# Short side units nested in long ones in a hybrid Mamba and attention kernel on eight cores

### Which function is being tuned?

```python
x = x + L0_attn_a_ref(layernorm(x), ...)   # Mamba-2 block, x: (8, 4096, 1024)
x = x + L0_ffn_ref(layernorm(x), W_r, W_k, W_v, mu_r, mu_k)
x = x + L0_attn_b_ref(layernorm(x), ...)   # 16 heads of 64, RoPE, causal softmax
x = x + L0_ffn_ref(layernorm(x), W_r, W_k, W_v, mu_r, mu_k)

def L0_ffn_ref(x, ...):                    # the "mix"
    x_prev = x shifted by one token
    xr = mu_r * x + (1.0 - mu_r) * x_prev
    xk = mu_k * x + (1.0 - mu_k) * x_prev
    r = sigmoid(einsum('btc,dc->btd', xr, W_r))
    k = einsum('btc,dc->btd', xk, W_k)
    return r * einsum('btc,dc->btd', square(relu(k)), W_v)
```

### What was edited?

Three new things are in the order of the side units. Short units (T3, T2, PM) no longer take a turn of the banks of their own: one that is followed by a long unit is placed inside it, in the other bank, after its first matmuls (`dealt`, `nest`, `banks`). A block now opens with the eight K units of its first mix, four of them ahead of the projection P, and the Q/K/V units come after the eighth. QK and PM alternate instead of going in pairs. Layer-norm pieces are spread by `open_at`. Mix 14 moves from block 7 to the part behind the attention, so two mixes stand there and not one. On VectorE the second reciprocal and the normalisation of the last pair of a block come ahead of the side work.

```diff
-MIXES_AT = {5: [8], 6: [9, 10], 7: [11, 12, 13, 14], POST: [15]}
+LEAD = 4
+MIXES_AT = {5: [8], 6: [9, 10], 7: [11, 12, 13], POST: [14, 15]}
 PE_KINDS = ("T3", "QK", "PM", "V", "T2", "K", "R", "W", "P", "BR")
 ACT_KINDS = ("T3", "T2", "V", "R")
+SHORT = ("T3", "T2", "PM")
...
 def qkv_units(mg):
-    out = [("T3", mg, tt) for tt in range(4)]
-    for m in range(0, 16, 2):
-        out += [("QK", mg, m), ("QK", mg, m + 1), ("PM", mg, m), ("PM", mg, m + 1)]
-    return out + [("V", mg, half * 4 + tt) for half in range(2) for tt in range(4)]
+    out = [("QK", mg, 0)]
+    for m in range(1, 16):
+        out += [("PM", mg, m - 1), ("QK", mg, m)]
+    return out + [("PM", mg, 15)] + [("V", mg, half * 4 + tt) for half in range(2) for tt in range(4)]
...
         if blk == PRE:
             units += qkv_units(0) + [("BR", 0, 0), ("BR", 0, 1)]
         else:
-            units = (qkv_units(blk + 1) if blk + 1 < NMEGA else []) + units
+            if blk + 1 < NMEGA:
+                units[8:8] = qkv_units(blk + 1)
             if blk >= 1:
-                lead = 4 if blk + 1 < NMEGA else 2 if blk < POST else 0
-                units[lead:lead] = [("P", blk - 1, g) for g in range(8)]
+                units[LEAD:LEAD] = [("P", blk - 1, g) for g in range(8)]
         side += [(blk, u) for u in units]
     for blk in range(PRE, POST + 1):
         todo = []
-        if blk + 1 <= NMEGA - 1 and blk != PRE:
-            todo.append((("T3", blk + 1, 0), front("3", blk + 1), ("W", blk + 1, 7)))
-        for mi in mixes[blk]:
+        t3 = [("T3", blk + 1, tt) for tt in range(4)]
+        for i, mi in enumerate(mixes[blk]):
             todo.append((("K", mi, 0), front("2", mi) + [("T2", mi, tt) for tt in range(4)]
                          + [("MX", mi, cc) for cc in range(8)],
-                         ("P", mi - 8, 7) if mi >= 8 else None))
-        if blk == PRE:
-            todo.append((("T3", 0, 0), front("3", 0), ("W", 0, 7)))
-        for before, items, after in todo:
+                         ("P", mi - 8, 7) if mi >= 8 else None, 2 if blk == 0 else 1))
+        if blk == PRE or blk + 1 < NMEGA:
+            todo.append((("QK", blk + 1, 0), front("3", blk + 1) + t3, ("W", blk + 1, 7), 1))
+        for before, items, after, per in todo:
             flat = [u for _, u in side]
             at = flat.index(before)
             lo = flat.index(after) + 1 if after else 0
+            n = 0
             for item in reversed(items):
-                at = max(at - 1, lo)
-                while at > lo and side[at][1][0] not in PE_KINDS:
-                    at -= 1
+                if n % (per if item[0] == "MX" else 1) == 0:
+                    at = max(at - 1, lo)
+                    while at > lo and not open_at(side, at, item[0]):
+                        at -= 1
+                n += 1
                 side.insert(at, (side[at][0] if at < len(side) else blk, item))
     return side
+def open_at(side, at, kind):
+    if side[at][1][0] not in PE_KINDS:
+        return False
+    if kind not in SHORT:
+        return True
+    before = at - 1
+    while before >= 0 and side[before][1][0] not in PE_KINDS:
+        before -= 1
+    return side[at][1][0] not in SHORT and side[before][1][0] not in SHORT
...
+def within(short, unit):
+    kind, mg = unit[0], unit[1]
+    if short[0] == "PM":
+        return True
+    if short[0] == "T3":
+        return not (kind in ("QK", "V") and mg == short[1])
+    return not (kind in "KRW" and mg == short[1])
...
+def dealt(items):
+    out, nested, k = [], {}, 0
+    while k < len(items):
+        n, w = PARTS.get(items[k][0], (0, 0))
+        if n == 0:
+            k += 1
+            continue
+        nxt = k + 1
+        while nxt < len(items) and items[nxt][0] not in PE_KINDS:
+            nxt += 1
+        if items[k][0] in SHORT and nxt < len(items) and PARTS[items[nxt][0]][0] == 8 \
+                and within(items[k], items[nxt]):
+            nested[nxt] = k
+        else:
+            out += [(k, j, w) for j in range(n)]
+        k += 1
+    return out, nested
+def nest(rounds, nested):
+    for long, short in nested.items():
+        at = [r for r, mine in enumerate(rounds) if any(d[0] == long for d in mine)]
+        first = rounds[at[0]]
+        started = sum(d[0] == long for d in first)
+        if len(at) > 1 and started >= 5:
+            first.append((short, 0, 0))
+        elif len(at) > 1:
+            rounds[at[1]].insert(0, (short, 0, 0))
+        else:
+            i = [d[:2] for d in first].index((long, 4))
+            first.insert(i + 1, (short, 0, 0))
+    return rounds
...
-        ps = [i for i, u in enumerate(items) if u[0] == "P"]
+        deal, nested = dealt(items)
+        ps = [i for i, d in enumerate(deal) if items[d[0]][0] == "P"]
         p0, p1 = (ps[0], ps[-1] + 1) if ps else (0, 0)
         last = rounds - 2 // ROUND
-        n0, n1 = (4 // ROUND, (4 * qm + 2) // ROUND) if ps else (0, 0)
-        for lo, hi, s0, s1 in ((0, p0, 0, n0), (p0, p1, n0, n1), (p1, len(items), n1, last)):
-            total = sum(n * w for n, w in (PARTS.get(u[0], (0, 0)) for u in items[lo:hi]))
-            done, k, j = 0.0, lo, 0
+        n1 = (4 * qm + 2) // ROUND if ps else 0
+        n0 = min(3, n1 - 1) if ps else 0
+        dealing = []
+        for lo, hi, s0, s1 in ((0, p0, 0, n0), (p0, p1, n0, n1), (p1, len(deal), n1, last)):
+            total = sum(d[2] for d in deal[lo:hi])
+            done, i = 0.0, lo
             for r in range(s0, s1):
                 mine = []
...
+def banks():
+    at, before, bank, freed, open_ = 1, {}, {}, {}, None
+    for it, k0, k1 in PRE_PARTS + sum(SIDE_PARTS, []) + POST_PARTS:
+        if k0 == 0:
+            if open_ is None:
+                at = 1 - at
+                bank[it] = at
+            else:
+                bank[it] = 1 - bank[open_]
+            freed[it] = before.get(bank[it])
+            before[bank[it]] = it
+            if open_ is None and k1 < PARTS[it[0]][0]:
+                open_ = it
+        if it == open_ and k1 == PARTS[it[0]][0]:
+            open_ = None
+    return bank, freed
+BANK, FREED = banks()
...
-    u = UNIT[it]
-    if k0 == 0 and u >= 2:
-        before = UNITS[u - 2]
+    before = FREED[it]
+    if k0 == 0 and before is not None:
...
             dve_f_recip(c, e, pair - 1, 0)
+            if cc == 0:
+                dve_f_recip(c, e, pair - 1, 1)
+                dve_f_norm(c, e, pair - 1)
         for _, it in SIDE[at:SIDE_END[r]]:
             dve_f_side(c, e, it)
         at = SIDE_END[r]
-        if kt == 2 and pair > 0:
+        if kt == 2 and pair > 0 and cc > 0:
             dve_f_recip(c, e, pair - 1, 1)
             dve_f_norm(c, e, pair - 1)
     dve_f_copy(c, e, 8 * NMEGA - 1)
```

More of the change, by code:

```diff
@@ L1232, in share @@
     pre = at
+    lead = alone([u for _, u in SIDE[:pre]])
     for qm in range(NMEGA):
@@ L1239, in share @@
         base = at - len(items)
-        ps = [i for i, u in enumerate(items) if u[0] == "P"]
+        deal, nested = dealt(items)
+        ps = [i for i, d in enumerate(deal) if items[d[0]][0] == "P"]
         p0, p1 = (ps[0], ps[-1] + 1) if ps else (0, 0)
         last = rounds - 2 // ROUND
-        n0, n1 = (4 // ROUND, (4 * qm + 2) // ROUND) if ps else (0, 0)
-        for lo, hi, s0, s1 in ((0, p0, 0, n0), (p0, p1, n0, n1), (p1, len(items), n1, last)):
-            total = sum(n * w for n, w in (PARTS.get(u[0], (0, 0)) for u in items[lo:hi]))
-            done, k, j = 0.0, lo, 0
+        n1 = (4 * qm + 2) // ROUND if ps else 0
[4 more added lines that the diff above has]
+            done, i = 0.0, lo
             for r in range(s0, s1):
                 mine = []
[L1249 to L1263, removed]
+                while i < hi and (done < total * (r - s0 + 1) / (s1 - s0) - 1e-6 or r == s1 - 1):
+                    mine.append(deal[i])
+                    done += deal[i][2]
+                    i += 1
+                dealing.append(mine)
+        whole = set()
+        for mine in nest(dealing, nested):
+            whole |= {k for k, j, _ in mine if j == PARTS[items[k][0]][0] - 1}
+            k = 0
+            while k < len(items) and (k in whole or items[k][0] not in PE_KINDS):
+                k += 1
+            ends.append(base + k)
+            parts.append(merged(mine, items))
         for r in range(last, rounds):
@@ L1266, in share, with alone, merged @@
             parts.append([])
-    return pre, ends, parts
-SIDE_PRE, SIDE_END, SIDE_PARTS = share()
+    return pre, lead, ends, parts, alone([u for _, u in SIDE[at:]])
+def alone(items):
+    deal, nested = dealt(items)
+    return merged(nest([deal], nested)[0], items)
+def merged(deal, items):
+    out = []
+    for k, j, _ in deal:
+        if out and out[-1][0] == items[k] and out[-1][2] == j:
+            out[-1][2] += 1
+        else:
+            out.append([items[k], j, j + 1])
+    return out
+SIDE_PRE, PRE_PARTS, SIDE_END, SIDE_PARTS, POST_PARTS = share()
 def side_tables():
@@ L1306 @@
```

(18 more changed lines are left out.)

### Where does the old version spend its time?

How to read it: one execution, slowest core, us unless ns; L and a number is a source line. 1 busy time by engine, 2 the same in 40 slices (tenths; PEclk the granted TensorE clock), 3 DMA queues, 4 the chain that set the end, 5 groups by cost and what they waited for, 6 DMA issues and landing times.

```text
span 4322.0 us, 72483 instructions; the slowest of 8 cores (4285.9 to 4322.0 us)
## 1 busy us (share of the span) xinstructions
PE 3535.7 (82%) x21546; PEld 1526.6 (35%) x21546; DVE 2399.3 (56%) x3777; ACT 2263.6 (52%) x2978; POOL 298.2 (7%) x389
## 2 busy tenths in 40 slices
PE   3277888888888885778797988889889989999996
PEld 2233444444444442323232333333333333333332
DVE  4577585575665845656665555363464455535534
ACT  3255474474554721113253646667567767777761
POOL 0001010010110100011010001000000000000000
PEclk6588999999999998989898999999999999999997
DMA  5476233334332214544545454543444544544344
GB/s 144 149 245 177 87 99 109 95 98 100 100 111 87 69 48 152 181 155 138 175 138 181 131 183 118 181 130 132 173 149 152 183 135 155 182 162 179 131 143 151
DMA packets 210062, 606.10 MB, mean 140 GB/s; under 512 B 31328, under 2 KB 55008, under 8 KB 194656
## 3 DMA queue, kind: packets, MB, share of 16 engines
q1 hardware_dynamic: 167408, 441.67, 30.8%
q0 software_dynamic: 23856, 84.31, 6.7%
q10 hardware_dynamic: 18432, 75.51, 5.6%
HBM read 514.24 MB, written 119.01 MB: 147 GB/s over the span
## 4 chain that ended last, share of the span: by engine, by line
PE 43%; DVE 8%; issue 5%; ACT 3%; DMA 3%; DVEq 0%; ACTq 0%; SPq 0%; POOL 0%; POOLq 0%
PE pA L1604 6%; PE pT L1516 6%; PE pT L1529 5%; PE pT L1533 5%; PE pB L1610 5%; PE pEF L1578 4%; PE pT L1539 3%; PE pT L1546 3%; PE pCD L1578 3%; PE pT L1523 2%; ACT pt L1703 1%; DVE tr L1769 1%; DVE xrF L1819 1%; DVE t L1784 1%; DVE den L1871 1%
## 5 line engine op out<-in xcount | busy, mean ns | idle before, releaser
L1703 ACT ACTIVATE pt<-pEF,ebias 128x1024 bf16<-128x1024 f32 x576 | 615.5, 1069 | 746.3 <-PE pEF L1578 466.1
L1703 ACT ACTIVATE pt<-pCD,ebias 128x1024 bf16<-128x1024 f32 (+1 forms) x576 | 585.1, 1016 | 0.0
L1604 PE MATMUL pA<-pt,vb 128*64 128x512 bf16 (+3 forms) x2304 | 444.5, 384 | 3.6 <-ACT pt L1703 1.2
L1610 PE MATMUL pB<-pt,ones 128*64 128x512 bf16 (+3 forms) x2304 | 428.5, 373 | 0.0
L745 PE MATMUL pA<-xnb,winm 128*128 128x512 bf16 x1152 | 316.6, 424 | 128.6 <-DMA winm<-winb_h 55.4
L1027 DVE SCALAR_TENSOR_TENSOR acc<-xs,convw_sb,acc 128x512 f32<-128x512 bf16 x384 | 327.2, 852 | 60.1 <-ACT acc L940 31.5
L1516 PE MATMUL pT<-xn,wsm 128*128 128x512 bf16 x1024 | 279.7, 416 | 69.7 <-DVE t L1784 57.4
L1529 PE MATMUL pT<-xkF,wsm 128*128 128x512 bf16 x1024 | 252.9, 393 | 51.1 <-DVE xrF L1819 49.0
L956 ACT ACTIVATE M<-pCD 128x1024 bf16<-128x1024 f32 x128 | 131.1, 1024 | 257.7 <-PE pCD L802 257.2
L745 PE MATMUL pB<-xnb,winm 128*128 128x512 bf16 x1024 | 243.9, 381 | 17.5 <-ACT sz L989 17.5
L1533 PE MATMUL pT<-wbg,xrF 128*128 128x512 bf16 x1024 | 247.9, 382 | 12.4 <-ACT th L1666 11.7
(11 more groups left out here) (185 smaller groups left out, 5645.1 us busy)
## 6 DMA issues: line engine op xcount, KB each, us to landing
winm<-winb_h SPq DMA_DIRECT2D x238, 256.0 KB, 2.7
xa<-x SPq DMA_DIRECT2D x96, 512.0 KB, 5.3
xb<-x SPq DMA_DIRECT2D x96, 512.0 KB, 8.1
wsm<-wkb_h SPq DMA_DIRECT2D x128, 256.0 KB, 3.2
wbg<-wrb_h SPq DMA_DIRECT2D x32, 1024.0 KB, 7.5
wbg<-wfb_h SPq DMA_DIRECT2D x32, 1024.0 KB, 5.7
x<-xb POOLq DMA_DIRECT2D x64, 512.0 KB, 3.0
wsm<-wqkb_h SPq DMA_DIRECT2D x128, 256.0 KB, 3.3
```

The costliest lines, as they stand in the source:

```text
L1604: e.matmul(c.pb["A"][64 * half:64 * half + 64, off:512], c.vb[:, slot + kt * 128 + 64 * half:slot + kt * 128 + 64 * half + 64], c.pt[:, pt ...
L1610: ins = e.matmul(c.pb["B"][64 * half:64 * half + 64, off:512], c.ones64, c.pt[:, pt + half * 512:pt + half * 512 + 512 - off], start=(kt = ...
L1703: c.f.exp.up(e.activation(out, banks, AF.Exp, bias=c.ebias[:, 1:2], scale=0.125))
```

### How long did it take before?

| what | value |
|---|---|
| time, median of 3 executions | 4324.12 us (4321.8 to 4581.79) |
| time of the profiled execution | 4323.99 us |
| its span on the slowest core (core 7) | 4322.0 us |
| spans of the 8 cores | 4285.9 to 4322.0 us |
| TensorE busy | 3535.7 us (82%) |
| VectorE busy | 2399.3 us (56%) |
| ScalarE busy | 2263.6 us (52%) |
| GpSimd busy | 298.2 us (7%) |
| mean granted TensorE clock, core 7 | 0.919 |

### Faster or slower?

The edit saved 2.8% of the run time.

The changed kernel takes 4199.84 and 4203.86 us where the kernel before takes 4321.8 and 4324.12 us: a ratio of 0.972, with a 95% interval of 0.9678 to 0.9762, or some 121 us.

A forecast was written before the change was run, and what follows sets the result against it. TensorE was taken to set the attention stage's time, busy 185 of 200 us in late blocks, so gains had to be idle time and low clock: 50 + 15 + 28 + 10 - 14 = 89 us, giving 4235 us, range 4180 to 4295.

The forecast's parts named there:

- 50 of the 81 us of waits around PM: Attention blocks: placing each PM inside the following QK unit hides 50 of 81 us that TensorE waits for drains.
- 15 of the 57 us of waits for normalised rows: Transposes outside the tail: K units ahead of the projection and the spread front hide perhaps 15 of 57 us.
- Fewer idle gaps give back some low clock: TensorE's granted clock: fewer idle gaps were estimated to give back 10 us.
- 28 us gained behind the attention: Tail: with mix 14 beside the one mix's waits there, 28 of 35 us were to be gained.
- 14 us lost in block 7: Mix 14 moves 50 us out, but block 7 shrinks less as each step's exponential keeps its latency: 14 us lost.
- The strongest way to a slower kernel: VectorE's mix arithmetic at block ends delays K units and score drains; block 7 does not shrink, nesting gives 20: about 4355 us.

### Why was the prediction too low a gain?

The forecast was 4235 us, a gain of 89 us, from a sum of five terms; measured were 4200 to 4204 us and 121 us. It had the direction and the cause right, and one term far off: the price of TensorE's low clock. The main cause of the measured gain is shown by three runs. With nothing nested and QK and PM in pairs again, but everything else changed, the kernel took 4277 us, 75 of the 121 us lost; with only the PM units nested it took 4187 us (one execution), so none of the gain was lost; with only the old order of blocks 0 to 6 put back it took 4227 us, 25 us lost. What makes the kernel faster is that a PM no longer stands in its own turn of the two banks, where TensorE waited first for the drain that the PM reads and then for the drain of a PM. The kernel with nothing nested had 39.0 and 30.6 us of these two waits in blocks 1 to 6, the changed kernel 6.2 and 12.8 us.

- The idle time: the forecast took 50 of the 81 us of waits around PM and 15 of the 57 us of waits for normalised rows, 65 us in all. In blocks 1 to 6 the idle time of TensorE (median of the eight cores, as below) fell from 183.9 to 115.8 us, by 68 us, so this part was right in sum. Of its two terms, the first waits fell on core 7 from 80.9 to 19.0 us, but some of that came up elsewhere: nesting without the new order took 43 us of idle time away. The waits for normalised rows (49.1 us in these blocks) vanished, but 15.6 us of waits for K weights and some for drains came up: the new order without nesting took 23 us away.
- The clock, and here lies the step that failed: "Fewer idle gaps give back some low clock, 10 us as an estimate". It gave back 39 us. In blocks 1 to 6 TensorE was at half clock for 153.9 us before and for 41.0 us after, and 114.6 and 35.9 us of that were work, which takes twice its time. By the same count the low clock gave back 28 us with nesting alone and 18 us with the new order alone, shares that overlap. Two things brought the low clock. Behind a pair of gaps around a PM (1.03 and 0.93 us on core 7 at 2565 us) the 3.4 us of work that followed ran at half speed, which costs 1.7 us on top of the gaps; this was so at 13 to 20 of some 34 such places of a core, not at all of them. And at the heads of the blocks the clock stayed low behind the waits for normalised rows, 17.1 us long at the head of block 4, with 7.1 us of work in it. The price could have been read from the windows around 2565 us of the trace of before, or from the mean granted clock of the blocks (0.91 to 0.95 in blocks 1 to 4). That the clock has a price of its own was shown by a run that added matmuls: with 102 more of them in the kernel before, placed beside these gaps, it took 4310 and not 4325 us. The Trainium skill, in "TensorE: Matmul & The Clock Gate", section "A second HAM failure mode: psum-queue depth-cycling", describes this: short idle times of TensorE between groups that cycle through PSUM banks make the clock go to and fro between half and full. This case's trace agrees, with the 0.50 granted from 2565.1 to 2568.5 us.
- The tail: the forecast took 28 us gained behind the attention less 14 us lost in block 7, 14 us in all. Block 7 and the part behind it are 17.6 us shorter together, near the forecast, but in part by luck: with mix 14 put back into block 7 they were only 8.2 us longer, and the whole took 4205 us, next to nothing more. The move itself is worth about 8 us and not 14, and the other 9 us come from block 7, which was that much shorter with the rest of the change in. What cut the move is a new wait of 11.6 us: the weights for mix 14's last K units stood in the queue of SyncE behind mix 15's input, which waits for stores of the projection. Loading them first turned this into a wait of 11.0 us for VectorE, which stood at that same input; the part behind the attention became 3.9 us shorter.
- The strongest way to a slower kernel, VectorE late at the end of each block, did not come true: its busy time stayed at 2397.5 us (2399.3 before), the heads of the blocks lost their waits for normalised rows, and block 7, with one mix less, became 53.6 us shorter.

Not tested alone are the earlier reciprocal and normalisation on VectorE, the spread of the layer-norm pieces, and the alternation of QK and PM without nesting.

The Trainium skill, in "Perfetto Trace Analysis", section "Optimizing Tensor Performance", advises to let independent groups of matmuls rotate through the PSUM banks, so that the drain of one overlaps the next. The trace of before agrees only for long units: with a strict rotation of two banks and units of one and of eight matmuls, TensorE waited for the drain of 0.75 us on VectorE at 34 of the 96 PM units in blocks 1 to 6 (36.8 us).

### What carries over to other kernels?

Where short units share a few banks with long ones, put the short one inside the long one, in the other bank: the drain that it reads is hidden by the matmuls ahead of it and its own drain by those behind. Price a repeated gap of TensorE with the stretch of low clock behind it: look at the granted clock of the microseconds after a gap, add half of the work that lies in them, and count how many of the gaps have such a stretch. And a wait that is removed on one in-order list (a DMA queue, VectorE) is gained only if the next thing in the list of the other engine is ready as well.

### What did the runs show of the hardware?

Adding work made a kernel faster: with 102 matmuls more it took 4310 us against 4325 us. In blocks 1 to 6 the time at half clock fell from 153.9 to 111.7 us, and the slow work saved (19 us) together with the idle time that was filled (17 us) outweighed the work added (18 us). At one place a gap of 0.93 us with one of 0.39 us behind it was followed by score matmuls at their full speed (0.39 us), where in the kernel before gaps of 1.03 and 0.93 us were followed by a granted clock of 0.50 and score matmuls of 0.61 us. No gap in that place was longer than 1.03 us. But such a pair does not always bring the low clock: it followed 13 to 20 of some 34 gaps before a PM, by core, and on core 4 of the kernel before gaps of 1.47 and 0.89 us at 2566 us were followed by score matmuls of 0.39 us. What decides between the two is not shown here.
